# The one-channel projection with a joint hidden product on more buffers, logits computed transposed and turned back, and a staggered expert tail

**Trace summary.** One profiled execution on the slowest core, in us unless ns is written; L12 is line 12 of the kernel. 1 busy time (PEld: TensorE's weight loads), 2 busy tenths in 40 slices (PEclk: granted clock), 3 DMA queues, 4 the chain that ended last, 5 costly groups with the idle time before them and its releaser, 6 DMA issues.

```text
span 553.7 us, 21597 instructions; the slowest of 8 cores (543.9 to 553.7 us)
## 1 busy us (share of the span) xinstructions
PE 485.4 (88%) x10091; PEld 304.1 (55%) x10091; DVE 278.1 (50%) x393; ACT 216.9 (39%) x326; POOL 202.7 (37%) x116
## 2 busy tenths in 40 slices
PE   8899978898998989899899979989998598769993
PEld 5786534555965546596556569646544111226572
DVE  2651646358745635874563666555330000694647
ACT  1435422334730133373014347201435568444522
POOL 0605113949352097935209963520000000350011
PEclk9999987999999689999969999996999599898977
DMA  5010133100012410000241000026000000000000
GB/s 130 34 54 4 27 75 94 51 4 4 9 27 47 122 51 4 4 8 27 45 127 51 2 8 4 27 55 207 7 2 4 1 1 1 1 0 1 0 0 20
DMA packets 8040, 18.54 MB, mean 33 GB/s; under 512 B 1616, under 2 KB 3792, under 8 KB 7824
## 3 DMA queue, kind: packets, MB, share of 16 engines
q1 hardware_dynamic: 6960, 16.08, 10.9%
q10 hardware_dynamic: 960, 1.08, 1.0%
q0 software_dynamic: 32, 0.00, 0.0%
HBM read 10.35 MB, written 0.26 MB: 19 GB/s over the span
## 4 chain that ended last, share of the span: by engine, by line
PE 63%; DVE 16%; ACT 9%; issue 7%; DMA 3%; SPq 1%; ACTq 0%; DVEq 0%
PE ps L958 12%; PE ps L972 12%; PE ps L877 11%; PE ps L902 7%; PE ps L944 5%; ACT arena L1077 5%; PE ps L832 4%; DVE modes L1153 3%; DVE arena L1104 2%; DMA arena<-modes 2%; DVE arena L1119 2%; PE ps L841 2%; DVE modes L1163 2%; ACT arena L1068 2%; PE ps L362 1%
## 5 line engine op out<-in xcount | busy, mean ns | idle before, releaser
L281 POOL TENSOR_TENSOR arena<-arena 128x1024 f32<-128x1024 f32 (+1 forms) x52 | 83.1, 1629 | 149.2 <-DMA arena<-sw 94.4
L1077 ACT ACTIVATE arena<-ps,arena 128x1024 f32<-128x1024 f32 x64 | 69.1, 1114 | 167.4 <-PE ps L972 167.3
L266 POOL TENSOR_TENSOR modes<-arena 128x1024 f32<-128x1024 f32 x42 | 100.4, 2430 | 29.0 <-DVE arena L1119 27.8
L958 PE MATMUL ps<-arena 64*64 64x512 f32 x512 | 78.8, 610 | 3.7 <-ACT arena L1031 1.7
L877 PE MATMUL ps<-arena 128*64 128x80 f32 x2048 | 72.9, 233 | 1.5 <-DVE arena L1119 0.9
L877 PEld LDWEIGHTS ps<-arena 128*64 128x64 f32 x2048 | 71.6, 138 | 3.0 <-DVE arena L1119 1.4
L1163 DVE STREAM_TRANSPOSE arena<-ps 128x1024 f32<-128x1024 f32 x32 | 38.2, 1230 | 59.8 <-PE ps L944 59.8
L1043 ACT ACTIVATE modes<-ps 128x320 f32<-128x320 f32 x128 | 55.7, 438 | 27.4 <-PE ps L877 14.7
L1119 DVE STREAM_TRANSPOSE arena<-modes 128x1024 f32<-128x1024 f32 x48 | 55.0, 1209 | 16.8 <-PE ps L972 9.0
L1163 DVE STREAM_TRANSPOSE modes<-ps 128x1024 f32<-128x1024 f32 x32 | 38.8, 1237 | 38.9 <-PE ps L944 38.7
L1145 DVE STREAM_TRANSPOSE arena<-ps 128x512 f32<-128x512 f32 (+1 forms) x48 | 31.5, 694 | 45.2 <-PE ps L902 45.2
(11 more groups left out here) (143 smaller groups left out, 525.7 us busy)
## 6 DMA issues: line engine op xcount, KB each, us to landing
arena<-sw SPq DMA_DIRECT2D x8, 640.0 KB, 5.1
arena<-modes SPq DMA_DIRECT2D x24, 100.0 KB
modes<-modes SPq DMA_DIRECT2D x24, 100.0 KB
arena<-tail_w SPq DMA_DIRECT2D x1, 1804.5 KB, 9.6
arena<-sw SPq DMA_DIRECT2D x4, 320.0 KB, 4.0
modes<-x SPq DMA_DIRECT2D x4, 256.0 KB
arena<-modes SPq DMA_DIRECT2D x16, 50.0 KB
arena<-modes ACTq DMA_DIRECT2D x8, 100.0 KB
```

The source lines that it names most:

```text
L266: ops.tensor_tensor(halves[e % 6].rearrange("p (h w) -> p h w", w=32), src[:, 0], src[:, 1], ALU.subtract if odd else ALU.add).then_inc(do ...
L281: nc.gpsimd.tensor_tensor(dst, src.to_broadcast([128, 8, Q, CH]), own.to_broadcast([128, 8, Q, CH]), ALU.mult).then_inc(w_spread, 1)
L958: ins = mm(bank8(out_pair(l, n) + g)[cols], cw[rows, rows], xcols(8 * o + 2 * k + g, i)[rows], start=True, stop=False)
L1077: nc.scalar.activation(dst, src, ACT.Gelu, bias=cb).then_inc(x_ready, 2)
```

**Old kernel.**

| what | before |
|---|---|
| median of 3 runs | 557.19 us |
| busy in the slowest core: PE, DVE, ACT, POOL | 485.4, 278.1, 216.9, 202.7 us |
| chain that ended last: PE, DVE, ACT, issue, DMA | 63%, 16%, 9%, 7%, 3% |
| PE idle before the inverse transform over h (L944), mostly for the DMA | 9.5 us, 5.7 of it |
| end of the last layer's Gelus, end of the projection, end of the span | about 429, 472, 554 us |

**Task.**

```python
x = coords @ fc0_w + fc0_b                       # 3 -> 32 channels, 64x64 pixels, 128 images
for sw, cw, cb in four_layers:
    x1 = spectral_conv(x, sw)                    # rfft2, 20x20 modes mixed, irfft2
    x  = gelu(x1 + einsum('bchw,oc->bohw', x, cw) + cb)
h = (gelu(x @ fc1_w + fc1_b) @ fc2_w + fc2_b)    # 32 -> 64 -> 1: a 64x64 map, read as 64 tokens of 64
# attention (wkv is a scan over the tokens; p and q are its sums) and a squared-relu network
h = layernorm(h + attention_block(h))
# experts: hidden H (256), 8 experts, the best one taken
H = gelu(h @ W1 + b1); probs = softmax(H @ Wg + bg); assign = argmax(probs)
out = sum_e where(assign == e, probs[:, e] * (H @ Wd[e] + bd[e]), 0)
return layernorm(h + out)
```

**Change tried.** The Gelu buffers become 18 (eight, then a ring of ten in space that is free by then). `FC_ORDER` and the banks of `fc1` change: call 3 writes banks 0 to 3 and waits only for the last layer's pixels, not for Gelus of the projection; `fc2` waits only for its own buffers, one call of it stands ahead of each `fc1`, and four at the end. `load_v` gives its two halves of the first two image pairs to the two issuing queues, one half each, where one queue had both. The logits are computed with the gate weights as stationary side (16 matmuls of 128 columns), copied by VectorE and turned back by 8 small matmuls; one half of the bias product moves up between them. A product of the attention scan moves from VectorE to GpSimd, and the split of the expert weights to an earlier point. VectorE's sums, moments and aggregates of the expert groups become three loops, each one group behind the other. Warming matmuls go from 3, 1 to 4, 0, and the last one goes.

```diff
@@ -102,9 +102,11 @@
 
         TW = 4096
         T = [take(TW), take(TW)]
-        gel = [modes[:, 1024 * i:1024 * i + 1024] for i in range(8)] + [T[0][:, 1024 * (i % 4):1024 * (i % 4) + 1024] for i in range(24)]
 
         XT = take(4096)
+        GEL = ([T[i // 4][:, 1024 * (i % 4):1024 * (i % 4) + 1024] for i in range(8)]
+               + [XT[:, 1024 * i:1024 * i + 1024] for i in (2, 3)])
+        gel = [modes[:, 1024 * i:1024 * i + 1024] for i in range(8)] + [GEL[i % 10] for i in range(24)]
         Xt = [XT[:, 1024 * i:1024 * i + 1024] for i in range(4)] + [T[0][:, 1024 * i:1024 * i + 1024] for i in range(2)]
 
...
@@ -194,12 +197,13 @@
 
         UNITS = ((0, 0, 0), (0, 1, 0), (0, 2, 0), (0, 0, 1), (0, 3, 0), (0, 1, 1), (1, 0, 0), (0, 2, 1),
                  (1, 1, 0), (0, 3, 1), (1, 2, 0), (1, 0, 1), (1, 3, 0), (1, 1, 1), (1, 2, 1), (1, 3, 1))
-        HID_RING, EX_RING, TP_BANKS = (0, 1, 2, 4), (3, 5, 6), ((0, 7), (6, 0), (6, 0))
+        HID_RING, EX_RING, TP_BANKS = (0, 1, 2, 4), (3, 0, 2), ((0, 7), (6, 0), (6, 0))
 
         WARM_FIRST, WARM_SECOND = 3, 4
-        WARM = (3, 1, 11, 3, 1, 4, 1, 1)
-        FC_ORDER = tuple(range(0, 16, 2)) + tuple(range(1, 16, 2)) + tuple(range(16, 32))
-        FC1_PAIRS, FC2_BANK = (4, 6) * 4 + (4, 6, 2) * 8, 0
+        WARM = (4, 0, 11, 3, 1, 4, 1)
+        LG_BANKS = (7, 2)
+        FC_ORDER = tuple(range(0, 12, 2)) + tuple(range(1, 12, 2)) + tuple(range(12, 32))
+        FC1_PAIRS, FC2_BANK = (4, 6) * 3 + (0, 2) + (4, 6, 2) * 8, 0
 
         def fc_block(n):
...
@@ -296,9 +300,9 @@
             dst = ZS[g // 4].rearrange("p (h j o e) -> p j o h e", h=16, j=8, e=2)
             return dst[:, j0:j0 + 3:2, 16 * oh:16 * oh + 16], ps[:, z_pair(n):z_pair(n) + 2, :]
 
-        def load_v(eng, g, c0=0, c1=VW, loaded=None):
-
-            for kk in range(2):
+        def load_v(eng, g, c0=0, c1=VW, loaded=None, sides=(0, 1)):
+
+            for kk in sides:
...
@@ -407,14 +412,27 @@
             keep_warm(WARM[6])
             pe.wait_ge(hT_sb, 6)
             hidden("w1", w1_ps)
-            keep_warm(WARM[7])
+
+            def logits(i):
+
+                for m in range(2):
+                    f = TOK * (2 * i + m)
+                    for h in range(4):
+                        ins = mm(bank(LG_BANKS[i])[32 * h:32 * h + E, 0:128], cut["wg"][:, E * m:E * m + E],
+                                 part(hid[:, f:f + TOK], h), start=m == 0, stop=m == 1)
+                ins.then_inc(lgT_ps, 1)
+
+            pe.wait_ge(hid_sb, 2)
+            logits(0)
+            mm(bank(1), cut["ident"], dev, start=True, stop=False)
+            pe.wait_ge(hid_sb, 4)
+            logits(1)
             for i in range(2):
-                pe.wait_ge(hid_sb, 2 * i + 2)
                 for h in range(4):
-                    for m in range(2):
-                        k, f = 2 * h + i, TOK * (2 * i + m)
-                        ins = mm(bank(7)[:, E * k:E * k + E], part(hid[:, f:f + TOK], h), cut["wg"][:, E * m:E * m + E],
-                                 start=m == 0, stop=m == 1)
+                    rows = slice(32 * h, 32 * h + E)
+                    ins = mm(bank(4 + h)[:, E * i:E * i + E], lgT[rows, 128 * i:128 * i + 128], cut["ident"][rows, rows],
+                             start=True, stop=True)
             ins.then_inc(lg_ps, 1)
             pe.wait_ge(wd_split, 4)
             for n in range(TILES):
@@ -433,8 +451,9 @@
                 if n == 1:
 
                     pe.wait_ge(gates_in, 1)
-                    nc.tensor.transpose(bank(0)[0:64, 0:128], gate, cut["ident"]).then_inc(gT_ps, 1)
-                    mm(bank(1), cut["ident"], dev, start=True, stop=False)
+                    nc.tensor.transpose(bank(4)[0:64, 0:128], gate, cut["ident"]).then_inc(gT_ps, 1)
+                if n == 2:
+
                     pe.wait_ge(gT_sb, 1)
                     mm(bank(1), gT[0:64, :], cut["bd"][0:64, :], start=False, stop=True).then_inc(bd_ps, 1)
@@ -507,16 +526,18 @@
 
         def tail_gpsimd(pool):
             pool.wait_ge(tail_loaded, 16)
-            pool.wait_ge(ht_sb, 1)
+            pool.wait_ge(o_ps, LAYERS * 32)
             for m in range(2):
                 w = slice(TOK * m, TOK * m + TOK)
                 nc.gpsimd.tensor_tensor(r(wd_hi[:, w]), cut["wd"][:, w], zero.to_broadcast([128, TOK]),
                                         ALU.add).then_inc(wd_split, 1)
                 pool.wait_ge(wd_split, 2 * m + 1)
                 nc.gpsimd.tensor_tensor(r(wd_lo[:, w]), cut["wd"][:, w], wd_hi[:, w], ALU.subtract).then_inc(wd_split, 1)
+            pool.wait_ge(v_in, 1)
+            pool.wait_ge(exp_sb, 2)
+            nc.gpsimd.tensor_tensor(new_v, new_e, v_sb, ALU.mult).then_inc(new_v_in, 1)
             pool.wait_ge(top_in, 1)
             nc.gpsimd.tensor_tensor(past_e, o_all[:, 0:TOK], top_now, ALU.subtract).then_inc(past_in, 1)
-            pool.wait_ge(v_in, 1)
             pool.wait_ge(exp_sb, 3)
             nc.gpsimd.tensor_tensor(now_v, now_e, v_sb, ALU.mult).then_inc(pool_y, 1)
             pool.wait_ge(exp_sb, 4)
@@ -610,9 +631,8 @@
             dve.wait_ge(exp_sb, 2)
             step(nc.vector.tensor_tensor_scan(q_all[:, 1:TOK + 1], carry_e, new_e, 0.0, ALU.mult, ALU.add))
             nc.vector.memset(starts(q_all[:, 0:TOK]), 0.0)
-            dve.wait_ge(v_in, 1)
-            step(tt(new_e, new_e, v_sb, ALU.mult))
-            step(nc.vector.tensor_tensor_scan(p_all[:, 1:TOK + 1], carry_e, new_e, 0.0, ALU.mult, ALU.add))
+            dve.wait_ge(new_v_in, 1)
+            step(nc.vector.tensor_tensor_scan(p_all[:, 1:TOK + 1], carry_e, new_v, 0.0, ALU.mult, ALU.add))
             nc.vector.memset(starts(p_all[:, 0:TOK]), 0.0).then_inc(p_in, 1)
...
@@ -636,12 +656,23 @@
             layer_norm(x1, dev, ln_in)
 
 
+            def logits_out(i):
+
+                c = slice(128 * i, 128 * i + 128)
+                dve.wait_ge(lgT_ps, i + 1)
+                nc.vector.tensor_copy(lgT[:, c], bank(LG_BANKS[i])[:, 0:128]).then_inc(lgT_sb, 1)
+
             for f in range(4):
                 c = slice(TOK * f, TOK * f + TOK)
                 dve.wait_ge(hid_sb, f + 1)
                 step(nc.vector.tensor_copy(r(hid_hi[:, c]), hid[:, c]))
                 tt(r(hid_lo[:, c]), hid[:, c], hid_hi[:, c], ALU.subtract).then_inc(hid_lo_sb, 1)
-
+                if f in (1, 2):
...
 
             dve.wait_ge(lg_ps, 1)
-            step(tt(lg, bank(7)[:, 0:E * TILES], cut["bg"], ALU.add))
...
@@ -681,20 +712,35 @@
                 else:
                     dve.wait_ge(*products(n))
                 m = 1 + (E // 2 if n < POOL_SUMS else E)
-                step(reduce(tile(moe, k), prod[k][:, 0:CT * m].rearrange("p (e c) -> p c e", e=m), AX.X, ALU.add))
-                step(moments(moe, k))
-                return aggregate(k)
+                reduce(tile(moe, k), prod[k][:, 0:CT * m].rearrange("p (e c) -> p c e", e=m), AX.X, ALU.add).then_inc(moe_in, 1)
+
+            def expert_moments(n):
+                dve.wait_ge(moe_in, n + 1)
+                moments(moe, gated_tile(n)).then_inc(bn_in, 1)
+
+            def expert_aggregate(n):
+                dve.wait_ge(bn_in, n + 1)
+                return aggregate(gated_tile(n))
 
             product(0)
             dve.wait_ge(gT_ps, 1)
-            nc.vector.tensor_copy(gT[0:64, :], bank(0)[0:64, 0:128]).then_inc(gT_sb, 1)
+            nc.vector.tensor_copy(gT[0:64, :], bank(4)[0:64, 0:128]).then_inc(gT_sb, 1)
             product(1)
             for n in range(2, TILES):
                 if n not in ACT_PRODUCTS:
                     product(n)
                 expert_sum(n - 2)
-            expert_sum(TILES - 2)
-            expert_sum(TILES - 1).then_inc(var_in, 1)
+                if n > 2:
+                    expert_moments(n - 3)
+                if n > 3:
+                    expert_aggregate(n - 4)
+            for n in range(TILES, TILES + 2):
+                expert_sum(n - 2)
+                expert_moments(n - 3)
+                expert_aggregate(n - 4)
+            expert_moments(TILES - 1)
+            expert_aggregate(TILES - 2)
+            expert_aggregate(TILES - 1).then_inc(var_in, 1)
             normalise(moe, res, out_ready)
@@ -752,8 +798,9 @@
                 sp.wait_ge(a_spread, l * 6 + 4)
                 sp.dma_start(stage[0:64, :], t["sw"][l, 256:320]).then_inc(staged[2], 16)
                 sp.wait_ge(s_sb, l * 15 + 15)
-                load_v(sp, 0, 0, VW // 2, v_first)
-                load_v(sp, 0, VW // 2, VW)
+                load_v(sp, 0, 0, VW // 2, v_first, sides=(0,))
+                load_v(sp, 0, VW // 2, VW, sides=(0,))
+                load_v(sp, 1, sides=(0,))
                 for g in range(2, PAIRS):
                     load_v(sp, g)
@@ -820,12 +867,14 @@
 
             def fc1(k):
 
-                if k in (0, 4):
-                    pe.wait_ge(x_ready, 148 if k else 132)
-                if k == 5:
-                    pe.wait_ge(x_ready, 152)
-                if k:
```

(55 more changed lines are left out.)

**Outcome.** Run time went down by 3.3%.

The kernel takes 539.49 us (median of four runs, 535.48 to 543.32) against 557.81 us before: ratio 0.9672, interval 0.9592 to 0.9752. The profiled execution took 540.95 us, with a span of 538.4 us in its slowest core.

A forecast was written before the change was run, and what follows sets the result against it. Where the change acts, the kernel was taken as one chain, with ScalarE's Gelus pacing the projection. Savings of 7 + 1 + 1.5 + 1 + 1 = 11.5 us, taken as 10.7, gave 546.5 us, 8 times in 10 between 542.5 and 551.5.

The forecast's parts named there:

- 7 us were forecast: Projection: with call 3 free of its wait and one sum per product, the late Gelu rhythm holds from the start; 7 us saved.
- a low clock at first: Start of the projection: 1 us added to the 34 us of Gelu pairs for a low clock.
- 14 pairs of Gelus at 2.4 us each: Projection: two Gelus and a 0.15 us bubble make 2.4 us per pair; 14 pairs make 34 us.
- one issue per layer at most, 1 us over four layers: Loads in the layers: splitting them over two queues spares at most one issue per layer, 1 us over four.
- logits and experts, 2.5 us forecast: Logits and expert groups: 1.5 us saved by the new logits, 1 us by the bias product and staggered sums.
- 1.5 were for the logits: Logits: 4.39 us of matmuls become three short steps with a copy, 2.5 us beyond the hidden product; 1.5 us saved.
- 1 for the experts' stage behind them: Expert groups: the 1.05 us bias product no longer holds up the third group, and staggered sums save waits; 1 us together.
- the staggered sums, counted at under 0.1 us each: Expert groups: staggering the sums saves some waits of under 0.1 us each, within a term of 1 us.
- priced at their own 4.39 us: Logits: the old matmuls were counted as 4.39 us, to be replaced by three short steps with a copy between.
- the scan's product on GpSimd, 1 us forecast: Tail: the scan's 1.57 us product goes to GpSimd beside VectorE's other scan; 1 us saved, as next steps wait a little.
- the sum of 11.5 us: Whole kernel: savings of 7, 1, 1.5, 1 and 1 us, taken as 10.7 because gains on one chain seldom all arrive.
- The way to a slower end: Projection: TensorE stays at 1.2 GHz, nearly 4 us per pair, stage some 50 us, kernel 561 us; slower by over 0.5%: 0.02.

**Why the prediction was wrong: the direction held, the size did not.**

The main cause of the 18.3 us is the new order of hidden products and sums in the projection, and it was named: ScalarE's Gelus should follow each other from the start. 7 us were forecast; from the last Gelu of the fourth layer to the bias add the stage went from 42.0 to 33.7 us, and with the old order put back alone it took 41.9 us and the kernel 547.88 us instead of 539.49. The term was 1.3 us short, as it kept 1 us for a low clock at first and 0.3 of rounding: the clock stayed at 1.00 in all eight cores. That 14 pairs of Gelus at 2.4 us each gave the stage so closely is partly luck. The pairs took 32.3 us, as the first ones follow each other without the bubble, and the last sums, which the forecast left out, add 1.4 us behind them. The new order has two halves. With the two old waits of the hidden products for Gelus put back alone the stage took 39.6 us, with the old places of the sums alone 37.2 us, and with the larger ring of Gelu buffers alone on the kernel before it stayed at 42.0 us (kernel ratio 1.0002, interval 0.9970 to 1.0034). So the 8.2 us come from pauses of TensorE that cost themselves and then the clock, and from two sums of 0.93 us between two hidden products; the two parts overlap, as alone they make 5.9 and 3.5 us.

**The first step that failed: the earlier split of the expert weights was given no term.** The prediction does not mention it. Before, GpSimd did it during the first layer norm, and VectorE's instructions with two inputs in SBUF took 1.21 us where they take 0.69 alone, and 2.44 us for two where they take 0.76. The stage from bias add to first scan went from 10.3 to 7.0 us, and with the split put back alone it took 9.9 us (kernel 543.20 us). That is 2.9 us: 2.0 from the stretched instructions, which the one core that kept its clock shows alone, and 0.9 from TensorE's clock, which fell to 0.50 behind them in the seven others, so that two products took 2.09 us for 1.14. The last 0.4 us was not isolated; the warming matmuls are the one other change in this stage. The Trainium skill's page "SBUF — State Buffer", section "Who interferes with whom", says that a VectorE instruction with two SBUF inputs contends with a GpSimd instruction that reads SBUF. By that rule the stretched instructions are to be expected, and the trace agrees with 1.21 for 0.69 us.

**The second: the loads, "one issue per layer at most, 1 us over four layers".** In layers 2, 3 and 4 the wait from the last copy of the modes to the first transpose fell from 6.0, 5.1 and 6.0 us to 4.1 each, 4.8 us together, and came back to 6.0, 5.1, 6.0 with the loads put back alone. The first matmul waits for the two halves of the first pair's load. SyncE issued both, and the second began some 0.65 us later than it does with one half on each queue. The matmul starts 3.1 us after the last copy instead of 5.0, so the 1.9 us gained are nearly three times one issue, where the forecast counted one at most. In the old order ScalarE's queue moved the second pair's loads, 100 KB each, beside the first pair's halves of 50 KB; that they stood in the way of the second half is likely, and no run shows it alone. Layer 1 lost 1.1 us, since three issues of ScalarE stand ahead of its evictions of the input product there (3.1 us on the chain for 1.8). The net is 3.7 us for 1. The Trainium skill's page "DMA: Bandwidth & Descriptors", section "Rules for kernel authors", says that spreading DMAs over issuing engines gives no bandwidth and only saves issue time. In the trace the rate is the same (89 to 113 GB/s in most slices of either kernel while these loads run), but more is saved than issue time: up to 1.9 us a layer where the issue is 0.65.

**The third: logits and experts, 2.5 us forecast, 3.9 measured.** Second residual to logits went from 13.5 to 12.4 us, logits to the end from 21.0 to 18.2. Of the 2.5 us, 1.5 were for the logits, which gave 1.1, and 1 for the experts' stage behind them, which gave 2.8. With the old logits put back alone the two took 13.5 and 20.4 us. In cores that kept the clock the last stage is 20.1 us before, 19.2 with the old logits and 18.2 after. So the staggered sums, counted at under 0.1 us each, gave 1.0 us with the later second half of the bias product, as VectorE's sums no longer set the pace, and the moved first half of the bias product with the rest of the logits' edit gave another 1.0. Left out was what comes behind the 32 matmuls of 8 columns, priced at their own 4.39 us: the granted clock fell to 0.50 in three of eight cores of the kernel before, the first expert matmuls took 0.43 us each for 0.23, and the stage 2.3 to 2.6 us more. The metric is the slowest core, so three are enough.

**The fourth: the scan's product on GpSimd, 1 us forecast, 0.1 measured.** The product of 1.57 us left VectorE's chain. The instructions behind it then ran longer, without a wait between them: the second scan took 2.09 us for 1.23, and a multiplication of two SBUF operands 1.56 for 0.68, as instructions of GpSimd of 2.18 us ran beside them. The product itself had been stretched in the same way, since one of its shape takes 0.69 us with GpSimd at rest; the stretch moved on to its successors. First scan to the product ahead of Wo took 14.8 us before and 14.7 after. This is read from the two traces; no run undid it alone.

Last, the sum of 11.5 us was cut to 10.7 because gains on one chain seldom all arrive. They did arrive, one behind the other, and all terms but the scan's had been too small or missing: by 1.3 us for the projection, 3.3 for the split's stage, 2.7 for the loads and 1.4 for logits and experts, less 0.9 for the scan. By medians over the cores the kernel ends 19.8 us earlier.

The range failed on the split and the loads. Its lower end of 542.5 us left 4 us for all that the sum did not know, and the split (2.9 us) and the loads (3.7 for 1) alone brought 5.6 us more than the forecast. The way to a slower end, a projection at 1.2 GHz throughout, had the right mechanism with the sign turned: it is the kernel before that ran 10.2 us of the stage at 0.50 in seven cores and 13.7 us in the eighth.

**What to carry to other kernels.**

Look at what a change does to the engines beside the chain: work of GpSimd moved away from VectorE's instructions with two SBUF inputs gave 2.9 us here, and work moved next to them took back all but 0.1 of the 1.6 us that it freed. Where two loads gate a stage, issue them from two queues, unless the second queue's engine has work that the chain waits for. Price a pause of TensorE, or a row of very short matmuls, together with the stretch of half clock behind it, and read the stage in every core, since the slowest one makes the time.

**What the runs showed of the hardware that was not expected.**

- A row of 32 matmuls with 8 moving columns, for which TensorE was counted busy without a gap (4.00 of 4.00 us), was followed by a granted clock of 0.50 in three of eight cores of the kernel before and in six of eight with these matmuls put back. The same product with 16 matmuls of 128 columns and 8 turns was not, in any of the changed kernel's eight cores: 1.00 in the window and the next.
- Two pauses of TensorE of 2.4 and 2.3 us, with one hidden product of 1.1 us between them, were followed by a clock of 0.50 in all eight cores, for 6.8 us in seven. One such pause alone was in two of eight, for 3.4 us; it cost 2.5 us there and 1.5 us in the six cores that kept the clock.
- VectorE's instructions with two SBUF inputs were stretched beside GpSimd's: from 0.69 to 1.21 us for 128x512, from 0.76 to 2.44 us for two of 128x256, and a scan from 1.23 to 2.09 us.
- The last stage of the changed kernel took 18.1 or 18.2 us in each of eight cores, and the projection's Gelus ended 32.3 us after the layer in each; before, the cores differed by up to 2.6 and 1.7 us. At full clock these stages repeat to a tenth of a us, and the spread between cores and runs that is left (535.48 to 543.32 us) lies in the layers, the fourth of which ended between 421.0 and 432.4 us by core.
